# A transformer front: from stages through HBM to one pipeline by heads

## The edit

The three stages of the front become one, with one list of PE's projection groups. A lead projects q of heads 0 and 1 and v of the first pair of heads while x arrives by quarters of the tokens. Then, inside a head, each slice of 512 tokens has an f group, a v group (of a later pair) and a q group (of the next head) in turn. The recurrence of slice j of a head is spread behind its f group: scores and transposes after the third group that follows, state updates after the fourth, outputs after the sixth, sums of squares after the eighth. Nothing of q, g, k, v and o goes through HBM; weights are laid out by heads in the inputs and loaded head by head into two buffers each. The first 512 columns of the output projection take the place of the projection groups at the end. f is evicted by min/max and a scan that clamps as it goes. ACT switches its function table where a silu stands beside exponentials.

The core of the diff (removed functions stand in the kernel above):

```diff
-    x_fm = dram("x_fm", [NK, 128, T])
-    wq = dram("wq", [NK, 128, H])
-    wf = dram("wf", [NK, 128, H])
-    wi = dram("wi", [NK, 128, H])
-    wo = dram("wo", [NK, 128, H])
+    x_fm = dram("x_fm", [NSL, 128, NK * 512])
+    wqh = dram("wqh", [NH, 128, NK * 128])
+    wfh = dram("wfh", [NH, 128, NK * 128])
+    wip = dram("wip", [NH // 2, 128, NK * 256])
+    wod = dram("wod", [4, 128, NK * 512])
...
+        units = []
+        for s in range(NSL):
+            units += [("q", 0, s), ("q", 1, s), ("v", 0, 2 * s), ("v", 0, 2 * s + 1)]
+        n_start = len(units)
+        units += [("f", 0, 0), ("f", 0, 1), ("v", 1, 0), ("v", 1, 1), ("f", 0, 2), ("v", 1, 2),
+                  ("f", 0, 3), ("v", 1, 3)]
+        for h in range(1, NH - 2):
+            for s in range(NSL):
+                units += [("f", h, s), ("v", h // 2 + 1, 4 * (h % 2) + s), ("q", h + 1, s)]
+        for s in range(NSL):
+            units += [("f", NH - 2, s), ("q", NH - 1, s)]
+        for s in range(NSL):
+            units.append(("f", NH - 1, s))
+        n_front = len(units)
+        for tt in range(CH):
+            units.append(("w", tt, 0))
+        at = {u: n for n, u in enumerate(units)}
+        NJ = NH * NSL
+        mj = [at[("f", j // NSL, j % NSL)] for j in range(NJ)]
+        cnt_ev = []
+        cnt_f = []
+        for u in units:
+            cnt_ev.append((cnt_ev[-1] if cnt_ev else 0) + (u[0] in "qv"))
+            cnt_f.append((cnt_f[-1] if cnt_f else 0) + (u[0] == "f"))
+        QL = mj[NJ - 4]
+        st_at, hp_at, o_at, ps_at, e_at, hb_at, oe_at = {}, {}, {}, {}, {}, {}, {}
+        for j in range(NJ - 5):
+            st_at.setdefault(mj[j] + 3, []).append(j)
+            hp_at.setdefault(mj[j] + 4, []).append(j)
+            o_at.setdefault(mj[j] + 6, []).append(j)
+            ps_at.setdefault(mj[j] + 8, []).append(j)
+            e_at.setdefault(mj[j] + 1, []).append(j)
+            hb_at.setdefault(mj[j] + 5, []).append(j)
+            oe_at.setdefault(mj[j] + 7, []).append(j)
+        e_at.setdefault(mj[NJ - 5] + 1, []).append(NJ - 5)
+
+        def new_run(j):
+            return j < NJ - 1 and mj[j + 1] - mj[j] > 3
+
...
+                def load_wq(h):
+                    if h >= 2:
+                        g.wait_ge(s_pj, at[("q", h - 2, NSL - 1)] + 1)
+                    g.dma_start(out=wq[:, (h % 2) * 2048:(h % 2 + 1) * 2048],
+                                in_=wqh[h]).then_inc(s_wq[h % 2], 16)
+
...
+                g.wait_ge(s_pj, at[("v", NH // 2 - 1, 7)] + 1)
+                g.dma_start(out=wob0[0][:], in_=wod[0][:, 0:4096]).then_inc(s_wo[0], 16)
...
+                def take(n):
+                    kind, a, b = units[n]
+                    src = pp[n % 3]
+                    if kind == "q":
+                        use(SILU)
+                        s_.wait_ge(s_pj, n + 1)
+                        if a >= 2:
+                            s_.wait_ge(s_B, NSL * (a - 2) + b + 1)
+                        c0 = (a % 2) * T + b * 512
+                        s_.activation(sq[:, c0:c0 + 512], src[:], AF.Silu).then_inc(s_ev, 1)
+                    elif kind == "v":
+                        s_.wait_ge(s_pj, n + 1)
+                        if a >= 2:
+                            s_.wait_ge(s_O, NSL * (2 * a - 3) + b // 2 + 1)
+                        s_.copy(vt[a % 2][:, b * 512:(b + 1) * 512], src[:]).then_inc(s_ev, 1)
+                    elif kind == "f":
+                        use(LOG)
+                        j = NSL * a + b
+                        e = et[j % 2]
+                        s_.wait_ge(s_pj, n + 1)
+                        if j >= 2:
+                            s_.wait_ge(s_F, j - 1)
+                        s_.activation(e[:], src[:], AF.Abs)
+                        s_.drain()
+                        s_.activation(e[:], e[:], AF.Exp, scale=-1.0)
+                        s_.drain()
+                        s_.activation(e[:], e[:], AF.Ln, bias=bcol(1)).then_inc(s_L, 1)
+
+                def exps(j):
+                    use(LOG)
+                    s_.wait_ge(s_A, j + 1)
+                    if j >= 2:
+                        s_.wait_ge(s_S, j - 1)
+                    s_.activation(ke[j % 2][:], wt[j % 2][:], AF.Exp, scale=-1.0, bias=bcol(3))
+                    s_.activation(ec50[j % 2][:].rearrange("p (c o) -> p c o", o=1),
+                                  ga[j % 2][:].rearrange("p (c t) -> p c t", c=4)[:, :, 127:128],
+                                  AF.Exp, bias=bcol(4))
+                    s_.drain()
+                    s_.activation(ga[j % 2][:], ga[j % 2][:], AF.Exp, scale=1.0,
+                                  bias=bcol(2)).then_inc(s_E, 1)
...
+                for n in range(n_start, QL + 2):
+                    take(n)
+                    for j in e_at.get(n, []):
+                        exps(j)
+                    for j in hb_at.get(n, []):
+                        state_bf(j)
+                    for j in oe_at.get(n, []):
+                        out_bf(j)
+                exps(NJ - 4)
...
+                def decay(j):
+                    r = j % 2
+                    src = pp[mj[j] % 3]
+                    v.wait_ge(s_L, j + 1)
+                    v.scalar_tensor_tensor(ga[r][:], src[:], 0.0, et[r][:], ALU.min, ALU.subtract)
+                    v.scalar_tensor_tensor(wt[r][:], src[:], 0.0, et[r][:], ALU.max, ALU.add).then_inc(s_F, 1)
+                    v.drain()
+                    for c in range(4):
+                        gc = ga[r][:, c * 128:(c + 1) * 128]
+                        v.tensor_tensor_scan(gc, gc, aclf[:], 0.0, ALU.add, ALU.max)
+                    v.drain()
+                    v.tensor_tensor(wt[r][:], ga[r][:], wt[r][:], ALU.add).then_inc(s_A, 1)
...
+                def scaled(j):
+                    h, s = j // NSL, j % NSL
+                    r = j % 2
+                    v.wait_ge(s_E, j + 1)
+                    v.tensor_scalar(ecC[r][:], ec50[r][:], math.exp(-SH), None, ALU.mult)
+                    for c in range(4):
+                        cs = slice(c * 128, (c + 1) * 128)
+                        v.tensor_scalar(kd[:, cs], ke[r][:, cs], ec50[r][:, c:c + 1], None, ALU.mult)
+                    if j >= 2:
+                        v.wait_ge(s_O, j - 1)
+                    c0 = (h % 2) * T + s * 512
+                    v.tensor_tensor(qe[r][:], sq[:, c0:c0 + 512], ga[r][:], ALU.mult).then_inc(s_B, 1)
+
+                def masked(j):
+                    v.wait_ge(s_S, j + 1)
+                    v.tensor_copy(ktm[:], tp[:, 0:512])
+                    v.tensor_tensor(ssb[j % 2][:], sp[:], trif[:], ALU.mult).then_inc(s_M, 1)
...
+                for j in range(NJ - 4):
+                    if new_run(j):
+                        masked(j)
+                        states(j)
+                        decay(j + 1)
+                        scaled(j + 1)
+                    else:
+                        decay(j + 1)
+                        masked(j)
+                        scaled(j + 1)
+                        states(j)
+                decay(NJ - 3)
+                masked(NJ - 4)
...
+                def bank_free(n):
+                    if n >= 3:
+                        kind = units[n - 3][0]
+                        if kind in "qv":
+                            t.wait_ge(s_ev, cnt_ev[n - 3])
+                        elif kind == "f":
+                            t.wait_ge(s_F, cnt_f[n - 3])
+                        else:
+                            t.wait_ge(s_wa, n - 3 - n_front + 1)
+
+                def columns(n, ks=range(NK)):
+                    kind, a, b = units[n]
+                    dst = pp[n % 3]
+                    if ks[0] == 0:
+                        bank_free(n)
+                        if kind == "q":
+                            t.wait_ge(s_wq[a % 2], 16 * (a // 2 + 1))
+                        elif kind == "f":
+                            t.wait_ge(s_wf[a % 2], 16 * (a // 2 + 1))
+                        elif kind == "v":
+                            t.wait_ge(s_wi, 16 * (a + 1))
+                        else:
+                            t.wait_ge(s_wo[0], 32)
+                            t.wait_ge(s_OE, NJ - NSL + a // 4 + 1)
+                    if kind in "qf":
+                        wt_ = wq if kind == "q" else wf
+                        for k in ks:
+                            c0 = (a % 2) * 2048 + k * 128
+                            mm = t.matmul(dst[:], wt_[:, c0:c0 + 128], xb[b][:, k * 512:(k + 1) * 512],
+                                          start=(k == 0), stop=(k == NK - 1))
+                    elif kind == "v":
+                        for i in range(2):
+                            c = 2 * b + i
+                            for k in ks:
+                                c0 = k * 512 + (c % 4) * 128
+                                mm = t.matmul(dst[:, i * 256:(i + 1) * 256], xb[c // 4][:, c0:c0 + 128],
```

(289 more changed lines are left out.)

851 lines of the change are left out of this document (266 added, 585 removed).

## The program it belongs to

```python
x = x + attn(layernorm(x));  x = x + ffn(layernorm(x))

# attn: b=8, s=2048, H=2048, NH=16, DK=DV=128
q = x @ Wq;  f = x @ Wf;  i = x @ Wi
q = q * sigmoid(q) * DK ** (-0.5)
g = log_sigmoid(f);  k = 1.0 - exp(g)
def step(h, inp):                       # scan over the tokens, each head
    h = h * exp(g_t)[..., None] + einsum('bhd,bhv->bhdv', k_t, v_t)
    o_t = einsum('bhd,bhdv->bhv', q_t, h)
res = rms_norm(o, g_weight);  return res @ Wo

# ffn: E=2 experts, FF=8192
probs = softmax(x @ gate_w.T);  sel = argmax(probs);  top_w = probs[sel]
h = silu(x @ w_gate[e]) * (x @ w_up[e]);  y = h @ w_down[e]
out = y * top_w                         # for the selected expert
```

## The kernel as it stood

| | |
|---|---|
| median of three runs | 5395.86 us |
| profiled execution | 5205.33 us, span 5203.6 us |
| PE busy | 4161.9 us (80%) |
| DVE busy | 1296.4 us (25%) |
| ACT busy | 872.8 us (17%) |
| PE busy tenths, 16 slices of 130 us from the start | 2 5 9 8 6 6 9 6 3 2 2 2 1 8 9 5 |
| granted clock in the same slices | 9 7 9 9 7 9 9 9 9 8 5 5 5 5 5 6 |

### One profiled run, no edit

One profiled execution on the slowest core, in us unless ns is written; L12 is line 12 of the kernel. 1 busy time (PEld: TensorE's weight loads), 2 busy tenths in 40 slices (PEclk: granted clock), 3 DMA queues, 4 the chain that ended last, 5 costly groups with the idle time before them and its releaser, 6 DMA issues.

```text
span 5203.6 us, 59086 instructions; the slowest of 8 cores (5166.1 to 5203.6 us)
## 1 busy us (share of the span) xinstructions
PE 4161.9 (80%) x22918; PEld 2220.9 (43%) x23232; DVE 1296.4 (25%) x2311; ACT 872.8 (17%) x1486; POOL 566.3 (11%) x663
## 2 busy tenths in 40 slices
PE   2598669632221895999999999984899999999997
PEld 0243224221111443555555555542455555555554
DVE  1401220155452561212212211211022122122122
ACT  2014552133333331000000000000000000000000
POOL 2000000000000003111111111111311111111113
PEclk9799999855555996999999999997899999999998
DMA  8244541311225666988888888873897777777775
GB/s 131 43 71 93 102 99 47 121 38 60 97 81 121 169 186 131 200 146 133 136 137 133 138 135 135 138 128 73 189 180 136 133 137 135 134 138 134 134 139 140
DMA packets 230239, 644.03 MB, mean 124 GB/s; under 512 B 82816, under 2 KB 140544, under 8 KB 172048
## 3 DMA queue, kind: packets, MB, share of 16 engines
q0 software_dynamic: 86256, 493.04, 52.9%
q1 hardware_dynamic: 143712, 147.19, 9.9%
HBM read 991.55 MB, written 97.57 MB: 209 GB/s over the span
## 4 chain that ended last, share of the span: by engine, by line
PE 57%; DMA 3%; issue 2%; POOL 0%; another core or an unknown queue 0%; ACT 0%; DVE 0%; DVEq 0%; POOLq 0%; ACTq 0%; SPq 0%
PE pu L1184 19%; PE pg L1177 19%; PE py L1202 18%; DMA xg<-xln_d,idxt 2%; DMA wsl<-wall,idxw 1%; PE pg L1156 0%; DMA yac<-x_d,idxt 0%; POOL tabu L981 0%; POOL wsl L1002 0%; ACT xs L1088 0%; DVE yac L1142 0%; DMA tabu<-tab_d,idxu 0%; POOL out_s L1022 0%; DVEq L959 0%
## 5 line engine op out<-in xcount | busy, mean ns | idle before, releaser
L1177 PE MATMUL pg<-xs,wsl 128*128 128x256 bf16 (+2 forms) x6016 | 1044.0, 326 | 29.9 <-issue 14.4
L1184 PE MATMUL pu<-xs,wsl 128*128 128x256 bf16 (+2 forms) x6144 | 1064.7, 327 | 0.0
L1202 PE MATMUL py<-wsl,hb 128*128 128x512 bf16 x4510 | 1003.4, 382 | 18.2 <-DVE yac L1142 11.7
L1177 PEld LDWEIGHTS pg<-xs,wsl 128*128 128x128 bf16 x6144 | 603.2, 98 | 428.7 <-issue 31.1
L1184 PEld LDWEIGHTS pu<-xs,wsl 128*128 128x128 bf16 x6144 | 603.0, 98 | 399.8 <-issue 0.6
L1202 PEld LDWEIGHTS py<-wsl,hb 128*128 128x128 bf16 x4608 | 454.0, 99 | 562.7 <-issue 30.7
L1132 DVE TENSOR_TENSOR hb<-tmp,pu 128x384 bf16<-128x384 bf16 (+2 forms) x384 | 212.7, 554 | 1824.8 <-PE pu L1184 1775.9
L1002 POOL DMA_INDIRECT wsl<-wall,idxw x384 | 360.1, 938 | 2658.7 <-PE pu L1184 1675.9
L1099 ACT ACTIVATE tmp<-pg 128x384 bf16<-128x384 f32 (+2 forms) x384 | 188.2, 490 | 2710.1 <-PE pg L1177 2654.2
L1142 DVE SCALAR_TENSOR_TENSOR yac<-py,tabu,yac 128x512 f32<-128x512 f32 x576 | 431.2, 751 | 684.6 <-PE py L1202 654.0
L316 PE MATMUL pp<-xb,wbuf 128*128 128x512 bf16 x2007 | 462.6, 385 | 170.8 <-ACT stq L360 90.5
(11 more groups left out here) (116 smaller groups left out, 1895.4 us busy)
## 6 DMA issues: line engine op xcount, KB each, us to landing
g_s<-stf SPq DMA_DIRECT2D x64, 256.0 KB, 2.3
gsl<-g_s SPq DMA_DIRECT2D x4, 4096.0 KB, 22.2
xt<-x_tm SPq DMA_DIRECT2D x16, 1024.0 KB, 7.4
x_d<-xt SPq DMA_DIRECT2D x16, 1024.0 KB, 7.7
xb<-x_fm POOLq DMA_DIRECT2D x16, 512.0 KB, 40.4
wbuf<-wq POOLq DMA_DIRECT2D x32, 256.0 KB, 44.2
q_s<-stq SPq DMA_DIRECT2D x64, 128.0 KB, 2.0
wbuf<-wf POOLq DMA_DIRECT2D x32, 256.0 KB, 16.8
```

What stands on the lines that cost most here:

```text
L1177: mm = t.matmul(pg[n % 2][:, 0:w * 128], wt[:, k * 128:(k + 1) * 128], xs[:, c0:c0 + w * 128], start=(k == 0), stop=(k == NK - 1))
L1184: mm = t.matmul(pu[n % 2][:, 0:w * 128], wt[:, H + k * 128:H + (k + 1) * 128], xs[:, c0:c0 + w * 128], start=(k == 0), stop=(k == NK - 1))
L1202: mm = t.matmul(py[y % 4][:], hb[:, h0:h0 + 128], wt[:, c * 512:(c + 1) * 512], start=(c == 0), stop=(c == FC - 1))
```

## Expected

PE was taken to bound the fused stage. Lead 120, groups 635, small matmuls 130, stalls 60, output projection 227 and ranking 85 made 1257 us, with some 3170 us of experts 4435 us; predicted 4470 us, range 4340 to 4680 us.

## On the chip

Change in run time: -11.3%.

The changed kernel takes 4617.61 us in the median of ten runs (4595.46 to 5194.15 us), the kernel before 5404.2 us beside it (5189.36 to 5738.7 us). The ratio is 0.8872, with an interval of 0.885 to 0.8894.

The account below looks back on a forecast made before the run.

Parts of the forecast that it names:

- PE would be the longest engine of the fused stage: Fused projections and recurrence: PE, 13 us a slice, bounds; ACT at about 9 us and DVE at about 8 us hide behind.
- the expert stage would stay: Expert matmuls behind the front: claimed unchanged at some 3170 us.
- the sum: Whole kernel: a front of 1257 us and the unchanged expert stage, giving 4435 us from the profiled 5205 us.
- lead up to the first f group: Start of the front: four slices of x, bounded by start-up and 32 normalising operations of 2.3 us, 120 us.
- 176 projection groups, small matmuls, stalls: Fused stage: 176 groups at 3.6 us, 635 us, plus small matmuls 130 us and stalls 60 us; 825 us together.
- output projection: End of the front: 64 groups at 3.6 us, 227 us.
- ranking, barrier, gathers: Steps between the output projection and the experts: as before the change, about 85 us.
- front: Everything ahead of the first expert matmul: 1257 us instead of 2030 us, about 770 us gained.
- the slow case: Fused stage: ACT-DVE chain does not fit, clock stays 0.54, front reaches 2300 us, kernel 5480 us; slower by over 2%: 0.01.
- The stall term: Fused stage: PE waits for the chain ACT-DVE-ACT-DVE, which needs nearly all of its three groups of time; 60 us.
- The small matmuls: Recurrence's matmuls between projection groups: 130 us, from about 170 us busy at half clock before.
- The loads of ACT and DVE: Recurrence work per slice in the fused stage: ACT about 9 us including two table loads, DVE about 8 us.

## Looking back

### Why the prediction was right in direction and too high in the gain

**The main cause of the gain is the overlap.** The front went from 2030 to 1449.5 us because the recurrence's ACT and DVE work and its small matmuls run behind projection groups. Before, the projections ended at 1038.6 us, and the recurrence and the wait for Wo behind it took 666 us more, with PE busy for 172 us at a granted clock of 0.54; after, both projections and recurrence end at 1066.5 us, at 0.94. With the fused kernel kept but each slice's chain left in front of PE, the time rose from 4615 to 5553.85 us, above the kernel before. With the stores' bytes put back (91.28 MB written instead of 47.24 MB) it stayed at 4608.89 us. Not all of the gain is shown to be the recurrence's overlap. 80 of the 666 us were a wait for Wo at the border of two stages, and the old recurrence itself waited up to 66 us (48.1 and 18.1 us of DVE's waits) for reloads from HBM; no run put reloads or barriers back. Part of the room had also been idle: in the old projections PE waited 112.7 us (90.5 and 22.2) for ACT's evictions, and with the f groups apart no such wait is left. The prediction's steps that PE would be the longest engine of the fused stage, with the rest behind it, and that the expert stage would stay, held: PE was busy for 83% of the stretch from 200 to 1000 us, and 93% with the masks put first.

**The size missed.** A gain of 770 us was forecast on the profiled 5205 us, to 4435 us, and 590.6 us were measured, to 4613.0 us. The 4470 us given lie nearer to the median of 4617.61 us than the mechanism deserves: 35 us of them were added on top of the sum, for no term of it, and the range of 4340 to 4680 us came from no term either. Against the median of 5395.86 us before the change this was a ratio of 0.83 (0.80 to 0.87), and 0.8872 was measured. Term by term, forecast and measured:

| term | forecast, us | measured, us |
|---|---|---|
| lead up to the first f group | 120 | 145 |
| 176 projection groups, small matmuls, stalls | 825 | 921 |
| output projection | 227 | 291 |
| ranking, barrier, gathers | 85 | 92 |
| front | 1257 | 1449 |

The 96 us of the second row are 80 us of waits above the 60 forecast and 46 us of lost clock, less some 50 us for small matmuls put too high; about 20 us of it and the 25 us of the lead were not taken apart. The arithmetic has slips beside this: the sum takes 3.6 us a group where its own reading gives 16 x 0.230 = 3.7 us, 64 x 3.6 is 230 and not 227, and the terms of the slow case add up to about 2240 us of front and not 2300.

**The stall term failed, in size and in reason.** It was put at 60 us, because the chain ACT-DVE-ACT-DVE, which has three groups of time, "needs nearly all of it". The updates waited 139.8 us in 54 waits, and it wasn't the chain's length: the scores of a slice were ready while DVE stood idle, waiting in its program for the log of the next slice's f group. With DVE's masks moved ahead of the decay (the first operations of the next slice), 5.9 us of the wait were left and the kernel took 4476 us, near the 4435 us of the sum. The order of the groups makes this case: the f group of slice j+1 is the third after that of slice j, exactly where the scores of slice j are issued. With f and v in turn and the q groups behind them the same wait vanished, and the kernel took 4469 to 4498 us. So that part of the change, q in turn inside the head, costs 116 to 146 us (2.5 to 3.2% of the time), as long as DVE's order inside the head is kept. The Trainium skill, "TensorE: Matmul & The Clock Gate", in its table of figures at the head, calls VectorE's queue a strict FIFO; the trace agrees: an operation with its inputs ready at 506.98 us started at 511.64 us on an engine that had been idle until 508.20 us.

**The stall cost more than itself.** The prediction had a lower clock only in its slow case and in the small matmuls. Behind the waits of 2.5 us part of the q groups ran at a granted clock of 0.50, the half speed of 1.2 GHz: 222.1 us for 780 recorded matmuls of the stretch from 200 to 1000 us, 0.285 us each, against 186.8/827 = 0.226 us for f. That is 0.059 x 780 = 46 us. (832 ran there, and some records are missing on this core; core 3 of the same execution has all of them, at 233.4/832 = 0.281 us, which makes 45 us.) Both losses went together: q at 202.3/895 = 0.226 us and a granted clock of 0.99 instead of 0.94 when the masks came first.

**The small matmuls were put too high.** 130 us were forecast from their busy time at half clock. In 200 to 1000 us PE was busy for 663.4 us, and the projections account for 598.3 us of it; 65 us for 52 slices are 1.25 us a slice, 80 us for 64 (core 3, with the q records complete, gives 1.1 us a slice and 72 us). This hid some 50 us of the stall term's error.

**The output projection took 64 us more than forecast**, 291 us, and 47 us more than the 244 us before the change. Its 1024 matmuls were counted at full speed and without gaps. Now they begin while the last slices of the recurrence are still in work, PE waits 39.3 us for DVE's ranks (18.3 us before), and in the last 110 us the granted clock is 0.78. DVE in turn waits 42.0 us for x rows from HBM. No run took this apart; the reason is read from the trace alone.

**The loads of ACT and DVE were sized about right.** About 9 and 8 us a slice were forecast; 462.35/52 = 8.9 us and 363.15/52 = 7.0 us were measured. An ACT table load took 1283 ns, 104 of them in that stretch. The Trainium skill, "ScalarE: Activation LUTs", section "What ACT_TABLE_LOAD costs", gives the same 1283 ns and adds a drain, about 2.66 us for a switch in all; by the trace only the load is there, as with the masks first an activation started 0.01 us after the end of a load (507.91 to 507.92 us), and the measurement decides. Nor did the loads bear on the end: with the masks first and 112 of them the kernel took 4476 us, with the q groups last and 34 of them 4469 to 4498 us.

### What to carry to other kernels

When independent stages are woven into one program, check each engine's program order against the times at which its inputs come: an engine that is 45% busy can still hold up the critical one if it waits for a late input with a ready operation behind it. Ask of each pair of offsets whether two events fall on the same group, as the next f group and the scores did here; either the order on the waiting engine or the spacing of the groups mends it, for 138 and for 116 to 146 us here. Before the bytes of an intermediate are blamed, see whether anything waits for them: 44 MB of stores did not lengthen this kernel, where the 9 us of weight waits that they brought fell into a wait that was there anyway, and the serial chain left in front of the matmuls cost 939 us.

### What the runs showed of the hardware

- Waits of 2.5 us once a slice were enough for PE to run part of the following group at half speed, in some slices and not in others: 0.50 from 499 to 501 us, and 1.00 behind the wait that ended at 513.02 us. With waits of 0.8 us at the same rate the granted clock was 0.99.
- A v group of 32 matmuls of 256 columns, each with its own weight load, took 3.66 us, and one of 16 matmuls of 512 columns 3.61 us: the doubled weight loads (98 ns each) hide behind matmuls of 256 columns.
- The 28 small matmuls of a slice (scores, transposes, updates, outputs and sums of squares) cost PE only about 1.1 to 1.25 us beyond the projection groups that they stand between.
